# Projection biases of four attention layers: constant-selection matmuls on TensorE, or row sums on GpSimd

### What is the reference?

```python
x = _layernorm(x) # then, for each of the 4 layers:
...
def _attention(x, aw, ab, pw, pb):
    qkv = (x @ aw + ab).reshape(B, S, H, 3 * HD)
    q, k, v = jnp.split(qkv, 3, axis=-1)
    qk = _hamilton(_to_quaternion(q), _to_quaternion(k))
    qkv_p = _hamilton(qk, _to_quaternion(v))
    f = jnp.fft.fftn(qkv_p.astype(jnp.complex64), axes=(-3, -2))
    out = jnp.fft.ifftn(f * _spectral_filter(S), axes=(-3, -2)).real
    a = out[..., 0] * (1.0 + 0.1 * _modulation(S))
    return a.reshape(B, S, E) @ pw + pb

def _layer(x, p):
    ln1w, ln1b, aw, ab, pw, pb, ln2w, ln2b, fw, fb, mw, mb = p
    x = x + _attention(_layernorm(x, ln1w, ln1b), aw, ab, pw, pb)
    h = _layernorm(x, ln2w, ln2b)
    h = jax.nn.gelu(h @ fw + fb, approximate=False) @ mw + mb
    return x + h
```

### What was edited?

The four bias products of a chunk, the selection `sel` and the split of the bias rows into two parts are gone. The rows are loaded for one layer at a time, broadcast to all 128 partitions, and GpSimd adds them in place to the chunk's block of x, once for each projection. Both sums stand between products 7 and 8 of GpSimd's order, and VectorE's sums of x with the banks wait for them.

```diff
-        brow = sbr("brow", 2, 2, E)
-        sel = sbr("sel", 2, P)
+        brow = sb("brow", 2, 2, E)
...
+            def load_rows(l):
+                after(sp, s["mb_pool"], NC * (l - 1))
+                for i, name in enumerate(("L0_attn_aproj_b", "L0_attn_mproj_b")):
+                    sp.dma_start(brow[:, l % 2, i, :], d[name][l].partition_broadcast(P)).then_inc(s["rows_in"], 16)
...
+                if c == 5 and 0 < l < L - 1:
+                    load_rows(l + 1)
...
-            def bias(b, g, i):
-
-                l = g // NC
-                row = brow[:, l % 2, i, :].unsqueeze(1).broadcast_to([P, 2, E])
-                pe.matmul(D[b], sel[:, l // 2, :], row, start=True, stop=False)
-
             def back(g):
...
                 for b in range(2):
-                    bias(b, g, 0)
                     for t in range(2):
                         at = (2 * b + t) * P
                         for k in range(EH):
                             mm = pe.matmul(D[b][:, t * E:(t + 1) * E], ham[:, k, at:at + P], back_w[:, g // NC, k, :],
-                                           start=False, stop=(t == 1 and k == EH - 1))
+                                           start=(k == 0), stop=(k == EH - 1))
...
-                bias(b, g, 1)
                 for t in range(2):
                     at = (2 * b + t) * P
                     for f in range(FC):
...
-                                       start=False, stop=(t == 1 and f == FC - 1))
+                                       start=(f == 0), stop=(f == FC - 1))
...
+            def add_row(g, i, read, done_):
+
+                pool.wait_ge(s["rows_in"], 32 * (max(g // NC, 1) + 1))
+                pool.wait_ge(s[read], g + 1)
+                now = xc[:, g % NC]
+                V.tensor_tensor(now, now, brow[:, g // NC % 2, i, :].unsqueeze(1).broadcast_to([P, CT, E]),
+                                ALU.add).then_inc(s[done_], 1)
...
                 if on(n - 1):
                     product(g, 6, b[1], c[3])
                     product(g, 7, b[1], c[2])
+                if on(n - 3) and n - 3 < NG - 1:
+                    add_row(n - 3, 1, "n2_act", "mb_pool")
                 if on(n - 1):
+                    add_row(n - 1, 0, "n1_act", "ab_pool")
                     product(g, 8, b[2], c[1])
                     product(g, 9, b[3], c[0])
...
             small_a(2)
+            add_row(NG - 1, 1, "n2_act", "mb_pool")
             for c in range(3, NC):
...
                 dve.wait_ge(s[what], 2 * g + b + 1)
+                dve.wait_ge(s["ab_pool" if done == "res1" else "mb_pool"], g + 1)
                 now = xc[:, g % NC, 2 * b:2 * b + 2, :]
                 V.tensor_tensor(now, now, D[b].rearrange("p (t e) -> p t e", t=2), ALU.add).then_inc(s[done], 1)
...
-            V.memset(tm[:, :, :], 0.0).then_inc(s["cleared"], 1)
-            V.memset(ones, 0.0)
...
-            def bias_rows():
...
-                if n == -1:
-                    bias_rows()
```

More of the change, by code:

```diff
@@ L181, in attention @@
         C, D = bank[4:6], bank[6:8]
-        names = """ident_in heads_in ap_in at_b_in rows_in zeroed cleared bq_pe bq_dve rows_dve compose_pe compose_dve
+        names = """ident_in heads_in ap_in at_b_in rows_in zeroed bq_pe bq_dve ab_pool mb_pool compose_pe compose_dve
             ln1_in at_w_in fc_in mp_in filt_in roll_in0 roll_in1 roll_in2
@@ L318, in _ @@
                                      d["L0_attn_aproj_w"][l].rearrange("(k p) n -> p k n", p=P)).then_inc(s["ap_in"], 16)
[L319 to L324, removed]
+            load_rows(0)
+            load_rows(1)
             load_fc(0)
@@ L434, in r @@
                 mm.then_inc(s["r_pe"], 1)
-            def bias(b, g, i):
-                l = g // NC
-                row = brow[:, l % 2, i, :].unsqueeze(1).broadcast_to([P, 2, E])
-                pe.matmul(D[b], sel[:, l // 2, :], row, start=True, stop=False)
             def back(g):
                 if g == 0:
-                    pe.wait_ge(s["rows_dve"], 1)
                     pe.wait_ge(s["compose_dve"], 1)
@@ L816, in _ @@
                     after(pool, s["ham_step"], OPS * g)
-                    if g == 0:
-                        pool.wait_ge(s["rows_dve"], 1)
                     times(tm[:, :, :], b[1], c[1]).then_inc(s["tm_pool"], 1)
@@ L959, in split_fc @@
                 ins.then_inc(s["fc_split_dve"], 1)
-            ones = tu[2][:, :, :].rearrange("p e t -> p (e t)")[:, 0:2 * P].rearrange("p (h n) -> p h n", h=2)
-            V.memset(tm[:, :, :], 0.0).then_inc(s["cleared"], 1)
-            V.memset(ones, 0.0)
[L964 to L968, removed]
             dve.wait_ge(s["bq_pe"], 1)
```

### What does the profiler show before the change?

How to read it: one execution, slowest core, us unless ns; L and a number is a source line. 1 busy time by engine, 2 the same in 40 slices (tenths; PEclk the granted TensorE clock), 3 DMA queues, 4 the chain that set the end, 5 groups by cost and what they waited for, 6 DMA issues and landing times. The chain is left out here.

```text
span 2462.9 us, 30113 instructions
## 1 busy us (share of the span) xinstructions
PE 2161.2 (88%) x8896; PEld 1575.0 (64%) x8897; DVE 1679.6 (68%) x2812; ACT 1266.0 (51%) x2187; POOL 1462.1 (59%) x1133
## 2 busy tenths in 40 slices
PE   4567999999999999999999999887159998499998
PEld 2235677677667667767767776776148887267665
DVE  3688898988899898888888988842225666222222
ACT  4445665665665666566666566333035664133332
POOL 2786778777877876887886787743324665211111
PEclk9769999999999999999999999988569999699999
DMA  5311112113112112211212111140323111511110
GB/s 158 95 57 35 43 43 65 44 35 95 35 43 67 41 43 69 60 35 56 60 35 77 50 46 43 37 142 31 70 62 128 49 62 62 207 45 49 51 49 23
DMA packets 113319, 153.62 MB, mean 62 GB/s; under 512 B 31467, under 2 KB 70143, under 8 KB 112640
## 3 DMA queue, kind: packets, MB, share of 16 engines
q1 hardware_dynamic: 104480, 126.71, 17.4%
q0 software_dynamic: 8704, 25.28, 2.8%
HBM read 82.37 MB, written 25.56 MB: 44 GB/s over the span
## 5 line engine op out<-in xcount | busy, mean ns | idle before, releaser
L496 PE MATMUL bank<-mp_w,hid 128*128 128x256 f32 x2048 | 454.8, 380 | 0.0
L413 PE MATMUL bank<-xt,at_w 128*128 128x512 f32 x768 | 379.6, 634 | 55.1 <-DVE cosv L925 52.5
L496 PEld LDWEIGHTS bank<-mp_w,hid 128*128 128x128 f32 x2048 | 390.8, 191 | 55.1
L1059 DVE TENSOR_TENSOR double<-double,tu 128x1024 f32<-128x1024 f32 x320 | 391.9, 1225 | 15.3 <-DVE double L1059 1.8
L413 PEld LDWEIGHTS bank<-xt,at_w 128*128 128x128 f32 x768 | 148.5, 201 | 244.0 <-issue 144.1
L614 ACT ACTIVATE cosv<-bank,bt 128x512 f32<-128x512 f32 x192 | 130.7, 681 | 309.4 <-PE bank L413 296.6
L645 ACT ACTIVATE hid<-bank,fcb 128x512 f32<-128x512 f32 x256 | 172.9, 688 | 140.2 <-PE bank L476 139.8
L474 PE MATMUL bank<-xt_hi,fc_hi 128*128 128x512 f32 x512 | 216.4, 423 | 29.8 <-ACT hid L645 23.1
L1750 POOL DMA_INDIRECT out<-last,toki x39 | 38.0, 975 | 275.6 <-DVE last L1971 267.0
L476 PE MATMUL bank<-xt_hi,fc_lo 128*128 128x512 f32 x512 | 201.2, 393 | 0.0
L475 PE MATMUL bank<-xt_lo,fc_hi 128*128 128x512 f32 x512 | 200.9, 392 | 0.0
(11 more groups left out here) (235 smaller groups left out, 4792.8 us busy)
## 6 DMA issues: line engine op xcount, KB each, us to landing
rol<-ring SPq DMA_DIRECT2D x96, 448.0 KB, 3.4
filt<-c_filter SPq DMA_DIRECT2D x32, 512.0 KB, 4.0
w_all<-L_ffn_W SPq DMA_DIRECT2D x8, 1024.0 KB, 6.4
w_all<-L_ffn_W POOLq DMA_DIRECT2D x8, 1024.0 KB, 7.3
rol<-ring SPq DMA_DIRECT2D x192, 32.0 KB, 3.0
in<-order SPq DMA_DIRECT2D x39, 130.0 KB, 2.1
last<-order SPq DMA_DIRECT2D x39, 129.0 KB, 2.1
last<-order SPq DMA_DIRECT2D x39, 128.0 KB, 2.1
```

What stands on the lines that cost most here:

```text
L413: mm = pe.matmul(C[i % 2], at_w[:, k, j, P * e:P * e + P], xt1[:, k, :], start=(k == 0), stop=(k == EH - 1))
L496: mm = pe.matmul(D[b][:, t * E:(t + 1) * E], hid[:, f, at:at + P], mp_w[:, f, :], start=False, stop=(t == 1 and f == FC - 1))
L1059: V.tensor_tensor(o, i0, i1, f).then_inc(s["ham_step"], 1)
```

### How fast was the old version?

| | before |
|---|---|
| time, median of 3 | 2469.48 us (2466.6 to 2469.97) |
| the profiled execution's own time | 2464.72 us |
| its span | 2462.9 us |
| granted TensorE clock, mean | 0.941 |
| PE busy | 2161.2 us (88%) |
| DVE busy | 1679.6 us (68%) |
| POOL busy | 1462.1 us (59%) |
| ACT busy | 1266.0 us (51%) |
| one chunk, from a start of `tm` to the next (900.12 and 947.01 us) | 46.89 us |
| VectorE's waits in that chunk | 3.00 us for PE's second projection, 1.17 us for ACT |

### What did the forecast say?

The prediction took a VectorE-GpSimd loop of 42.3 us, plus 4.7 us of sums and 1.5 us of contention, 48.5 us, to replace TensorE as the limit; 1.1 us for 28 chunks, +31 us, gave 2500 us, range 2430 to 2540.

### Did it help?

The kernel now needs 2.6% more time.

| | before | after |
|---|---|---|
| time, median (6 runs each) | 2469.53 us | 2533.3 us |
| ratio, 95% interval | | 1.0255 (1.024 to 1.0269) |
| the profiled execution's own time | 2464.72 us | 2534.61 us |
| its span | 2462.9 us | 2532.8 us |
| POOL busy | 1462.1 us | 1612.2 us |

The change is 64 us slower. Between the starts of the first and the last `tm` product the profiled executions take 1482.65 and 1550.31 us. That is 67.7 us of the 69.9 us by which the spans differ, so the loss lies in the 31 steps from chunk to chunk. In 11 of them 46.87 us became 48.6 us (+1.73 us each, 19.0 us together), in 10 it became 50.05 us (+3.19 us each, 31.9 us together). The other ten, among them those at the changes of layer and at both ends, give the remaining 16.8 us.

A forecast was written before the change was run, and what follows sets the result against it.

The forecast's parts named there:

- The loop from operation 1 over operation 12, product 7 and `tm` to the next operation 1 becomes the limit, at 48.5 us a chunk: Attention stage, VectorE and GpSimd: with the sums this loop takes 48.5 us, up to 1.6 us longer than the old chunk.
- I count 1.1 us for 28 chunks, +31 us: Attention stage: loss counted per chunk, below the loop's 1.6 us because some chunks at layer changes have other waits; +31 us.
- That is 42.3 us now, under 46.9: Same loop before the change: 22.2 us on VectorE plus 20.1 us on GpSimd, shorter than the 46.9 us chunk.
- Two sums, 4.7 us: GpSimd, each chunk: two added sums of 128x1024 at 2.34 us each, 4.7 us, taking the loop to 47.0 us.
- 1.5 us more: VectorE's operation 1, starting as tm ends, meets GpSimd's next product: 3.36 us in place of 1.89, loop 48.5 us.
- TensorE stays the limit at 45.3 us a chunk: Counter-case: sums or meeting cost less, VectorE absorbs the delay; 1.6 us times 28 less, 2425 us; chance of faster 0.27.

### Why the prediction got the direction and the loop after the change right, and missed the size

In what follows `tp` and `tm` are the products that GpSimd makes at the start of a chunk, products 0 to 9 those that come after them in the same order, and operations 1 to 22 VectorE's chain of sums over them. Operation 1 needs `tp` and `tm`, and product 7 waits for operation 12.

**The main cause.** The kernel is 2.55% slower because the two GpSimd sums, 4.7 us a chunk, stand behind product 7 on a closed loop between GpSimd and VectorE that sets the length of a chunk. The loop grew from 46.87 to 48.59 us, and in 10 chunks a fall of TensorE's clock brought it to 50.05 us. With the sums moved ahead of product 7, into a wait of 4.76 us that was there already, the kernel took 2466.0 us, the same as before (ratio 0.9997). With the bias products of TensorE kept and the sums added in the changed place, it took 2535.31 us, the whole loss.

**The loop from operation 1 over operation 12, product 7 and `tm` to the next operation 1 becomes the limit, at 48.5 us a chunk: right for the kernel after.** On GpSimd the loop goes through products 7, 8, 9, the norms, the differences, `tp` and `tm`. In the change, operation 1 waits 1.00 us for `tm`, where in the middle of the stage it didn't before, and the chunk took 48.59 us wherever TensorE's clock stayed up.

**"I count 1.1 us for 28 chunks, +31 us": wrong, and the step that failed.** The kernel lost 64 us. Two things are missing in this term. First, the forecast's own loop gave 1.6 us a chunk, and cutting it to 1.1 us for other waits had no row behind it: 21 of the 31 steps from chunk to chunk lost 1.73 us or more, and the ten others together also lost 16.8 us. The measured 1.73 us in all 31 steps would be 54 us. Second, the clock was not in the forecast at all. While VectorE is inside the long operation 1, TensorE waits 3.0 us for a cosine bank, and in 10 of 22 regular chunks its clock falls to the half level afterwards. In the chunk read here the granted clock is 0.66 on average in the 5 us that follow, four matmuls take 3.14 instead of 1.98 us and the next eight 4.17 instead of 3.60 us. VectorE then waits 1.20 us for their result inside the loop, and the chunk takes 50.06 instead of 48.59 us. Over 10 chunks that is 15 us more, and 54 and 15 us come near the 67.7 us by which the traces differ over these steps. With four matmuls repeated in that wait, TensorE did more work, 22 chunks took 48.6 to 48.8 us and one 50.1 us, and the time fell from 2533.3 to 2521.86 us. The Trainium skill, TensorE: Matmul & The Clock Gate, section HAM oscillation — how this bites in real kernels, describes bursts of matmuls that start at the lower level after a wait; the trace agrees for some chunks, while in others the same wait of 3.00 us left the clock at 1.00.

**"That is 42.3 us now, under 46.9": wrong for the kernel before, though it did not move the forecast.** The prediction took the loop to have 4.6 us of slack before the change. The sum left out the 3.85 us from the end of `tm` to the start of operation 1, and it took off the wait of 0.68 us before product 8, which the sums fill only after the change. With both, 42.3 us becomes 46.8 us. Measured piece by piece in the traces:

| piece of the loop | before | after, TensorE at full clock |
|---|---|---|
| end of operation 1 to end of operation 12 | 20.27 us | 20.3 us |
| start of product 7 to end of `tm` | 20.79 us | 24.87 us |
| end of `tm` to end of operation 1 | 5.74 us | 3.38 us |
| together, with a gap of 0.1 us before product 7 | 46.9 us | 48.6 us |
| measured chunk | 46.87 us | 48.59 us |

GpSimd's timeline before shows what fixed the third piece (`tm`, product 0, product 1):

```profile
900.12 2.37 POOL L784 TENSOR_TENSOR tm<-dif 128x1024 f32<-128x1024 f32 x1
902.42 2.38 POOL L784 TENSOR_TENSOR tu<-rol,cosv 128x1024 f32<-128x1024 f32 x1
904.74 2.40 POOL L784 TENSOR_TENSOR tu<-cosv,rol 128x1024 f32<-128x1024 f32 x1
```

Operation 1 began at 906.34 us, inside product 1, and ended at 908.23 us, 1.1 us after that product's end, and the row `tm`, product 0, product 1 has no gap. So the loop had no slack, and it was the limit already. With the products of TensorE and the sums both left out a chunk still took 46.85 us: operation 1 came 0.87 us earlier and took 0.83 us longer. Once product 1 was made to wait for operation 1 in that kernel, operation 1 took 1.22 instead of 2.72 us, a chunk 45.5 us, and the time went from 2465.01 to 2422.72 us. Both inputs of operation 1, `tm` and `tp`, are in SBUF, while VectorE's sums of a product onto PSUM took 1.22 us beside GpSimd's products too. The Trainium skill says this in SBUF — State Buffer, section Who interferes with whom: a VectorE instruction with two SBUF inputs contends with a GpSimd one that reads SBUF, and the one that issues first keeps the other out to its end. The trace agrees: issued 0.08 us after product 0 in the kernel after, operation 1 took 3.35 us.

**"Two sums, 4.7 us": right.** They took 4.73 us together. On the way from product 7 to `tm` they net 4.08 us: the wait of 0.68 us before product 8 is filled as forecast, product 8 grows from 2.40 to 3.33 us behind an operation of VectorE that took its turn, and the small operation after product 9 shrinks from 1.09 to 0.23 us.

**"1.5 us more" for operation 1 meeting product 0: right.** It took 3.35 us where 1.89 us stood before. What the prediction did not see is that the 1.89 us were such a meeting too, with product 1. Operation 1 now slips in behind product 0 and no longer behind product 1, so that its end comes 2.36 us sooner after `tm`, and 4.08 less 2.36 is the 1.72 us that a chunk grew. Making product 0 wait for operation 1 in the changed kernel brought the time from 2533.3 to 2491.81 us; operation 1 was short there and TensorE's clock stayed up, so this run does not part the two.

**"TensorE stays the limit at 45.3 us a chunk", the way to the other side: it did not come.** Removing the products brought 0.1% without the sums, and with them nothing clear of the noise. Only with product 1 held back as well, in the kernel without sums, did a chunk take 45.5 us; that TensorE sets those 45.5 us is not shown.

### What carries over to other kernels?

An operation added on an engine with idle time was free here only in front of that engine's wait (2466.0 us); behind it, it lengthened the loop that the wait belongs to (2533.3 us). When a chunk's length is to be explained, go round the loop and let the pieces add up to the whole chunk (here 20.3, 20.8 and 5.7 us, with a gap of 0.1 us, for 46.9 us): a loop that comes out short has a piece missing, and a "slack" on it may be an instruction that can't get in between two others. A consumer that stretches by just as much as it comes earlier (from 1.89 to 2.72 us here) is pinned by its neighbour, and a wait added to the neighbour can be worth more than work removed: here 42 us, where the four matmuls taken off TensorE in each chunk had brought 2 us.

### What did the runs show of the hardware?

A VectorE operation on two SBUF inputs took 1.22 us alone and 1.89, 2.72 or 3.35 us beside GpSimd's products, and in all three cases ended 1.1 us after the end of the product that it met; the product after it grew from 2.35 to 3.35 us. The same holds for the sums: ahead of product 7 both took 5.74 us instead of 4.73 us. An operation of VectorE with two SBUF inputs was issued inside the product before them and ended 1.1 us after it.

TensorE's clock fell to the half level after 11 of 14 waits of 2.95 to 3.06 us in the changed kernel, and after none of 8 waits of 2.74 to 2.80 us, all of which came in the chunk after a fall. The length of the wait alone does not decide it: in the kernel with products and sums the clock fell after 10 of 15 waits of 2.12 to 2.42 us and after none of 7 of 1.89 to 1.94 us. With the four repeated matmuls it fell after none of 22 waits of 1.24 to 1.36 us. What decides between chunks with the same wait is left open.
